# Score columns of W1 on GpSimd and VectorE in place of TensorE, in a two-layer graph attention kernel

## Chip, cores, metric

The program runs on all 8 cores of one Trainium2 chip. Each core has two of the 16 graphs of the batch; the cores don't talk to one another. The metric is the device time of the slowest core in microseconds (us), lower is better.

## What is computed

Two layers of graph attention over 1024 nodes with 512 features, 8 heads of 64, each with a residual and a layer norm. The reference, cut to what matters here (a layer of the first kind, a layer of the second kind, the chain):

```python
# layer 0, a additive attention vector, H=8 heads, d=64
Wh_r = leaky_relu((h @ W_r).reshape(B, H, N, d), 0.2)      # Wh_l alike, only its row score counts
e = Wh_l @ a + swapaxes(Wh_r @ a, 2, 3)
att = softmax(where(adj[:, None] > 0, e, NEG), axis=-1)
out = elu((att @ Wh_r).reshape(B, N, H * d))
# layer 1
h = einsum('bnf,hfo->bhno', x, W)                          # W: (8, 512, 64)
s1 = einsum('bhno,ho->bhn', h, a1)
s2 = einsum('bhno,ho->bhn', h, a2)
e = leaky_relu(s1[..., :, None] + s2[..., None, :], 0.2)
attn = softmax(where(adj[:, None] > 0, e, NEG), axis=-1)
out = einsum('bhnm,bhmo->bhno', attn, h)
# chain
x = layernorm(x + layer0(x, adj)); x = layernorm(x + layer1(x, adj))
```

## The kernel before

Each core works on B = 2 graphs of T = 8 tiles of 128 nodes; features come in KC = 4 chunks of 128. Every product is float32 in two parts: an operand is split into a rounded part (`hi`, by ScalarE) and the rest (`lo`, by VectorE), and a product is the sum of three matmuls.

**Layer 0.** For each tile of nodes, SyncE loads the transposed x (`load_xt`, line 466, a ring of four buffers, 256 KB each), ScalarE and VectorE split it (`split_x`), TensorE multiplies it by the split W_r (`project0`, lines 1163 to 1165, 12 matmuls), ScalarE applies the leaky slope (`leaky`, line 689). GpSimd multiplies the tile by the vector a (its own `leaky`, line 563) and VectorE reduces the product to 8 scores (`score`, line 892). When a graph has all 8 tiles, `top0`, `turn_top0`, `spread_top0` find the maximum of each head by way of TensorE, ScalarE takes the exponential, and for each head GpSimd multiplies Wh by it (line 571, into `xw`), ScalarE and VectorE split that (`weigh0`, lines 719 and 930, into `xs_sum`). ScalarE loads the adjacency matrix in tiles of 512 KB (`load_adj`, line 669, a ring of two) and VectorE turns each into a mask of 0 and 1 (`mask`, line 885; `at32` for the first graph, `at32b` for the second). `sum0` (line 1215) sums over neighbours: 16 groups of 16 matmuls for each graph. The first of a half graph waits for four xs_sum and all eight masks. VectorE divides (`divide0`), then elu, residual and norm, and x1 goes to memory.

**Layer 1.** x1 comes back, is turned, projected by W1 (`project1`). W1 is split too, and has 16 further columns, W1 a1 and W1 a2 for the eight heads, so that the projection delivers the scores with it. The layer's sums (`all1`, `sums1`) with gates on VectorE (line 1039) fill the time from 175 us on.

**W1's score columns, before.** SyncE loads W1 (`load_w1`, line 476, four transfers of W laid out by heads) and both vectors in one partition each (line 480). TensorE turns W1 in 16 transposes (`turn_w1`, line 1179) and the vectors (`turn_a`, line 1171), ScalarE copies the turned W1 out of PSUM (line 702), VectorE makes a matrix of the vectors by head (line 901, with `hsel` of GpSimd), and TensorE multiplies the two (`weigh_w1`, line 1187, plain float32). The result is split by `low_w1` (lines 706 and 906), W1 itself by `split_w1` (lines 694 and 896).

**What sets the order.** Each engine runs a list written out by hand (`ORDER`): names of steps with counts, taken in turn from the tables in `streams`. Engines meet at semaphores only. An engine that waits holds up all that stands behind it in its list, transfers that it issues too.

```python
def weigh_w1(_, k):
    if k == 0:
        pe.wait_ge(w1_t_ready, KC)
        pe.wait_ge(a_cols_ready, 1)
    for q in range(KC):
        mm = pe.matmul(ps_wa[:, k, :], w1_t[:, q, k * P:(k + 1) * P], a_cols[:, q, :, :].rearrange("p v h -> p (v h)"),
                       start=(q == 0), stop=(q == KC - 1))
```

## Time and profile before

| | |
|---|---|
| time, median of 3 runs | 387.38 us (386.67 to 387.97) |
| profiled execution: span of its slowest core (core 4) | 386.1 us |
| spans of the 8 cores | 382.3 to 386.1 us |
| TensorE matmul busy | 370.2 us, 96% |
| VectorE busy | 305.6 us, 79% |
| GpSimd busy | 263.3 us, 68% |
| ScalarE busy | 260.5 us, 67% |
| chain that ended last | TensorE 78%, VectorE 12%, DMA 6% |

The device time of the profiled execution is its span and the little that lies around it; the page gives the span alone. It is 1.3 us under the median of the runs. Busy times overlap. PE is TensorE, PEld its weight load, DVE VectorE, ACT ScalarE, POOL GpSimd, SP SyncE. A busy time says how full an engine was, the idle time before an instruction says who let it wait, and the chain of waits says which of these the end rested on.

### The profile page before, as it was taken

How to read it: one execution, taken by the hardware profiler on the slowest of the kernel's cores; microseconds unless marked ns; L12 is line 12 of the kernel's file. 1: busy time of each engine (PE TensorE's matmuls, PEld its weight loads, DVE VectorE, ACT ScalarE, POOL GpSimd, SP SyncE). 2: the span in 40 equal slices, each digit the busy share in tenths (PEclk: the TensorE clock that was granted, in tenths of full speed). 3: DMA queues.
4: the chain of work that ended last, by engine and by line, in shares of the span. 5: the costliest groups of instructions: out<-in, count | busy, mean ns of one | idle time of the engine just before them, and what ended most of it. 6: DMA issues, size and time to landing. Idle time of an engine off the chain costs nothing.

```text
span 386.1 us, 7919 instructions; the slowest of 8 cores (382.3 to 386.1 us)
## 1 busy us (share of the span) xinstructions
PE 370.2 (96%) x2827; PEld 356.4 (92%) x2827; DVE 305.6 (79%) x580; ACT 260.5 (67%) x737; POOL 263.3 (68%) x270
## 2 busy tenths in 40 slices
PE   8899999999999999999999999999999999999980
PEld 6688789999999998999999999999999999999980
DVE  2567688888868662338799889999999999998984
ACT  4455254065572764675667789699998888978994
POOL 2425377377826265533359799998998999988672
PEclk9999999999999999999999999999999999999996
DMA  7889757613468616321000000000000410000005
GB/s 191 222 190 248 223 146 203 180 40 109 110 201 235 220 55 180 96 67 43 2 2 2 3 0 3 0 2 3 1 2 29 145 48 27 31 29 19 11 29 190
DMA packets 19899, 34.11 MB, mean 88 GB/s; under 512 B 6034, under 2 KB 6034, under 8 KB 19860
## 3 DMA queue, kind: packets, MB, share of 16 engines
q1 hardware_dynamic: 17556, 25.21, 23.0%
q10 hardware_dynamic: 2304, 8.39, 7.5%
q8 instruction: 23, 0.38, 0.4%
q14 instruction: 16, 0.13, 0.1%
HBM read 25.20 MB, written 8.39 MB: 87 GB/s over the span
## 4 chain that ended last, share of the span: by engine, by line
PE 78%; DVE 12%; DMA 6%; issue 2%; ACT 1%; POOL 0%; ACTq 0%; DVEq 0%; POOLq 0%
PE ps_four L1312 14%; PE ps_pair L1288 13%; PE ps_y L1312 13%; PE ps_y L1215 8%; DVE gate L1039 6%; DMA hh<-adjT 5%; PE ps_pair L1215 4%; PE ps_four L1163 2%; PE ps_four L1165 2%; PE ps_four L1164 2%; PE ps_y L1239 2%; PE ps_y L1247 2%; PE ps_y L1246 2%; PE ps_y L1245 2%; PE ps_y L1241 2%; PE ps_y L1240 2%
## 5 line engine op out<-in xcount | busy, mean ns | idle before, releaser
L1039 DVE SCALAR_TENSOR_TENSOR gate<-ps_four,fac,at 128x512 fp32r<-128x512 f32 x256 | 172.0, 741 | 8.7 <-PE ps_y L1312 7.9
L1288 PE MATMUL ps_pair<-xs,at 128*128 128x260 f32 x512 | 72.4, 283 | 0.0
L1312 PE MATMUL ps_four<-xs,gate 128*128 128x260 f32 x512 | 68.4, 283 | 0.3 <-DVE gate L1039 0.3
L1312 PE MATMUL ps_y<-xs,gate 128*128 128x260 f32 x496 | 67.3, 282 | 0.0
L1288 PEld LDWEIGHTS ps_pair<-xs,at 128*128 128x128 f32 x512 | 66.8, 188 | 0.4
L1312 PEld LDWEIGHTS ps_four<-xs,gate 128*128 128x128 f32 x512 | 64.5, 188 | 0.7 <-DVE gate L1039 0.5
L1312 PEld LDWEIGHTS ps_y<-xs,gate 128*128 128x128 f32 x496 | 63.7, 188 | 0.5
L824 ACT ACTIVATE ax<-ps_pair,fac 128x130 f32<-128x130 f32 x128 | 40.4, 374 | 15.9 <-PE ps_pair L1288 15.7
L625 POOL TENSOR_TENSOR xs<-xw,xs 128x1040 fp32r<-128x1040 f32 x16 | 35.9, 2243 | 19.8 <-ACT xs L809 19.8
L642 POOL TENSOR_TENSOR ev<-ev,ax 128x520 f32<-128x520 f32 (+1 forms) x32 | 37.9, 1184 | 7.2 <-ACT ax L824 3.1
L639 POOL TENSOR_TENSOR ev<-ev 128x520 f32<-128x520 f32 (+1 forms) x32 | 35.0, 1095 | 2.7 <-ACT ev L845 2.6
L861 ACT ACTIVATE ev<-ev,rden 128x64 f32<-128x64 f32 x124 | 33.1, 357 | 2.6 <-DVE rden L1082 2.5
L571 POOL TENSOR_TENSOR xw<-wh,frp 128x520 f32<-128x520 f32 x16 | 19.6, 1239 | 20.4 <-ACT frp L712 13.5
L584 POOL TENSOR_TENSOR x_res<-x_res,rows_in 128x512 f32<-128x512 f32 x16 | 21.4, 1353 | 17.3 <-DMA x_res<-x 15.8
L737 ACT ACTIVATE x_res<-x_res,nbias,rstd 128x512 f32<-128x512 f32 x31 | 23.7, 809 | 12.5 <-DVE nbias L976 12.4
L563 POOL TENSOR_TENSOR rows_in<-wh,a_bc 128x512 f32<-128x512 f32 x16 | 20.5, 1298 | 16.6 <-ACT wh L689 8.9
L656 POOL TENSOR_TENSOR x_res<-x_res,ev 128x256 f32<-128x256 f32 (+1 forms) x32 | 23.1, 728 | 8.0 <-ACT ev L861 8.0
L842 ACT ACTIVATE ev<-ps_four,fac 128x130 f32<-128x130 f32 x64 | 22.0, 376 | 7.8 <-PE ps_four L1312 5.3
L680 ACT ACTIVATE xT_hi<-hh 128x512 fp32r<-128x512 f32 x16 | 10.1, 629 | 23.7 <-PE ps_four L1165 8.0
L619 POOL TENSOR_TENSOR xw<-hh,p 128x780 f32<-128x780 f32 x16 | 24.4, 1525 | 0.6
L879 DVE TENSOR_TENSOR xT_lo<-hh,xT_hi 128x512 fp32r<-128x512 f32 x16 | 14.4, 903 | 12.3 <-ACT xT_hi L680 12.2
L1163 PE MATMUL ps_four<-w,xT_hi 128*128 128x512 f32 x56 | 22.7, 406 | 1.0 <-DVE xT_lo L879 1.0
(168 smaller groups left out, 828.0 us busy)
## 6 DMA issues: line engine op xcount, KB each, us to landing
hh<-adjT ACTq DMA_DIRECT2D x16, 512.0 KB, 5.2
x_res<-x_scratch SPq DMA_DIRECT2D x24, 256.0 KB, 4.2
hh<-xT SPq DMA_DIRECT2D x16, 256.0 KB, 5.8
x_res<-x SPq DMA_DIRECT2D x16, 256.0 KB, 4.8
x_scratch<-x_res SPq DMA_DIRECT2D x16, 256.0 KB, 2.4
out<-x_res SPq DMA_DIRECT2D x16, 256.0 KB, 2.1
x_res<-W_r SPq DMA_DIRECT2D x4, 256.0 KB, 6.1
x_res<-W SPq DMA_DIRECT2D x4, 256.0 KB, 8.3
```

The costliest lines, as they stand in the source:

```text
L619: pool.tensor_tensor(xw[:, 0:S, :, :], hh[b][:, 0:S, h, :].unsqueeze(2).broadcast_to([P, S, 2, C]), p12[b][:, 0:S, :, h].unsqueeze(3).broa ...
L625: pool.tensor_tensor(xs[:, n % Q, :, 1:4:2, :], xw[:, :, :, :], xs[:, n % Q, :, 0:4:2, :].bitcast(F32), ALU.subtract).then_inc(xs_ready, 1)
L639: pool.tensor_tensor(e[:, :, 0:2, :], e[:, :, 0:2, :], e[:, :, 2:4, :], ALU.add).then_inc(ev2_ready, 1)
L642: pool.tensor_tensor(e[:, :, 0:2, :], e[:, :, 0:2, :], ax[n // 2 % 2][:, 0:tiles(m), head, :, :], ALU.add).then_inc(ax_added, 1)
L737: act.activation(r, r, ACT.Identity, scale=rstd[i][:, c:c + 1], bias=nbias[i][:, c:c + 1]).then_inc(normed, 1)
L824: ins = act.activation(ax[j % 2][:, i, e, :, :], ps_ax[:, e * 2 * C:(e + 1) * 2 * C].rearrange("p (a c) -> p a c", a=2), ACT.Copy, scale=f ...
L861: ins = act.activation(e[:, i, 3, 0:d], e[:, i, 2, 0:d], ACT.Copy, scale=rden[m % EV][:, i:i + 1])
L1039: ins = dve.scalar_tensor_tensor(out=gate[m % 2][:, u, :], in0=ps_b[m % 2], scalar=fac[b][:, 0, u, h:h + 1], in1=at32[:, u, half * NH:(hal ...
L1163: pe.matmul(y, hi[:, k, :], w0_hi[:, k, :], start=(k == 0), stop=False)
L1215: mm = pe.matmul(ps_sum[s % 3][:, 0:Q * C], at0[b][:, j, c * P:(c + 1) * P], xs0[:, j, part, g * Q:(g + 1) * Q, :], start=(j == 0 and part ...
L1288: mm = pe.matmul(ps_ax[:, 0:4 * C], at32[:, u, c * P:(c + 1) * P], xs[:, s:s + 2, u, 2:4, :].rearrange("p s a c -> p s (a c)"), start=(u = ...
L1312: mm = pe.matmul(gated_sum(M)[:, 0:4 * C], gate[m % 2][:, u, i * P:(i + 1) * P], xs[:, (b * H + h) % Q, u, :, :].rearrange("p a c -> p (a ...
```

## The change

The 16 score columns of W1 are computed elementwise: for each vector v and each chunk k of 128 rows GpSimd multiplies W1's chunk (rows in partitions, 512 columns) by the vector in all partitions, and VectorE reduces the 64 products of each head. That is 8 products (128x512) and 8 reductions (128x512 to 128x8). Gone are `turn_w1`, `turn_a`, `weigh_w1` on TensorE, the copies on ScalarE, `a_cols` and `hsel`. The host lays W1 out by rows and hands the vectors repeated over 128 partitions (`a_rows` 32 KB, `a12_rows` 512 KB). W1 and the vectors are staged in the upper half of `at32b`, so mask (1, 4) waits until W1 is split in both parts, and `load_w1` is issued two xT transfers later. All five lists are new.

```diff
     "tensor": (
-        "first0 project0*3 turn_w1*2 project0 turn_w1*2 turn_a project0*4 weigh_w1 project0 turn_top0 weigh_w1 "
-        "spread_top0 project0 weigh_w1 project0 weigh_w1 project0*2 sum0*2 project0 sum0*5 turn_top0 sum0 spread_top0 "
...
+        "first0 project0*8 turn_top0 project0 spread_top0 project0*4 sum0*3 project0 sum0*4 turn_top0 sum0 spread_top0 "
...
+            with ExitStack() as shared:
+                shared.enter_context(nc.sbuf_tensor("at32b_lower", [P, TH, N], F32))
+                w1_stage = shared.enter_context(nc.sbuf_tensor("w1_stage", [P, 2 * KC, D], F32))
             at32b = sb0("at32b", [P, T, N], F32R)
...
-        w1_raw = x_res[:, 0:KC, :]
-        w1_t = x_res[:, KC:2 * KC, :]
-        a12 = x_res[0:2, T, :]
+        w1_raw = w1_stage[:, 0:KC, :]
+        a12 = [w1_stage[:, KC + i, :] for i in range(2)]
+        w1_a = [w1_stage[:, KC + 2 + i, :] for i in range(2)]
...
             def load_w1(_, __):
                 for k in range(KC):
-                    sp.dma_start(w1_raw[:, k, :].rearrange("p (h o) -> p h o", h=H),
-                                 W[:, k * P:(k + 1) * P, :].rearrange("h p o -> p h o")).then_inc(w1_loaded, 16)
-                sp.wait_ge(w0_ready, KC)
-                for i, vec in enumerate((a1, a2)):
-                    sp.dma_start(a12[i:i + 1, :], vec.rearrange("h (o z) -> z (h o)", z=1)).then_inc(a12_loaded, 16)
+                    sp.dma_start(w1_raw[:, k, :], W_rows[k * P:(k + 1) * P, :]).then_inc(w1_loaded, 16)
+                for i in range(2):
+                    sp.dma_start(a12[i], a12_rows[:, i, :, :].rearrange("p h o -> p (h o)")).then_inc(a12_loaded, 16)
...
                 if m == 0:
-                    sp.wait_ge(w1_ready, 2)
                     sp.wait_ge(pick_ready, 1)
...
+            def weigh_w1(v, k):
+                n = v * KC + k
+                pool.wait_ge(w1_loaded, 16 * KC)
+                pool.wait_ge(a12_loaded, 32)
+                if n - 1 > 0:
+                    pool.wait_ge(wa_done, n - 1)
+                pool.tensor_tensor(w1_a[n % 2], w1_raw[:, k, :], a12[v], ALU.mult).then_inc(w1_a_ready, 1)
...
             def mask(b, u):
                 m = b * T + u
                 dve.wait_ge(adj_loaded[m % RING], 16 * (m // RING + 1))
+                if b == 1 and u == TH:
+                    dve.wait_ge(w1_ready, 2)
...
+            def sum_w1(v, k):
+                n = v * KC + k
+                dve.wait_ge(w1_a_ready, n + 1)
+                dve.tensor_reduce(wa[:, k, v, :], w1_a[n % 2].rearrange("p (h o) -> p h o", h=H), AX.X, ALU.add).then_inc(wa_done, 1)
...
-                if s == 0:
-                    dve.wait_ge(w1_ready, 2)
...
-                if s == 0:
-                    pe.wait_ge(w1_ready, 2)
```

**TensorE, at the first graph's maximum.** The rows are instructions of one engine in program order, of the kernel before:

```order
L1165 MATMUL ps_four<-w,xT_lo 128x512
L1197 MATMUL ps_pair<-ident,top_in 128x128
L1187 MATMUL ps_pair<-a_cols,x_res 128x16 x4
L1201 MATMUL ps_pair<-top_diag,ones_sq 128x8
L1163 MATMUL ps_four<-w,xT_hi 128x512
```

and of the change:

```order
L1151 MATMUL ps_four<-w,xT_lo 128x512
L1160 MATMUL ps_pair<-ident,top_in 128x128
L1149 MATMUL ps_four<-w,xT_hi 128x512
L1150 MATMUL ps_four<-w,xT_hi 128x512
L1151 MATMUL ps_four<-w,xT_lo 128x512
```

The product with `a_cols` stood between the turned maxima (line 1197, now 1160) and their spread (1201, now 1164); now a whole projection of 12 matmuls stands there, of which the last three rows are the first.

**GpSimd, from the first tile's scores to the first graph's weights.** `rows_in` is a tile times a, `w_stage` is W1 times a1 or a2, `xw` is Wh times the exponentials. Before:

```order
L563 TENSOR_TENSOR rows_in<-wh,a_bc 128x512 x8
L571 TENSOR_TENSOR xw<-wh,frp 128x520 x4
L563 TENSOR_TENSOR rows_in<-wh,a_bc 128x512 x2
L571 TENSOR_TENSOR xw<-wh,frp 128x520 x3
L563 TENSOR_TENSOR rows_in<-wh,a_bc 128x512
L571 TENSOR_TENSOR xw<-wh,frp 128x520
L563 TENSOR_TENSOR rows_in<-wh,a_bc 128x512 x5
L571 TENSOR_TENSOR xw<-wh,frp 128x520 x2
L584 TENSOR_TENSOR x_res<-x_res,rows_in 128x512
```

The change:

```order
L546 TENSOR_TENSOR rows_in<-wh,a_bc 128x512 x6
L555 TENSOR_TENSOR w_stage<-w_stage 128x512
L546 TENSOR_TENSOR rows_in<-wh,a_bc 128x512
L555 TENSOR_TENSOR w_stage<-w_stage 128x512
L546 TENSOR_TENSOR rows_in<-wh,a_bc 128x512
L555 TENSOR_TENSOR w_stage<-w_stage 128x512 x5
L562 TENSOR_TENSOR xw<-wh,frp 128x520 x2
L546 TENSOR_TENSOR rows_in<-wh,a_bc 128x512 x2
L562 TENSOR_TENSOR xw<-wh,frp 128x520 x4
L546 TENSOR_TENSOR rows_in<-wh,a_bc 128x512 x2
L562 TENSOR_TENSOR xw<-wh,frp 128x520 x2
```

Seven of the eight products of W1 stand ahead of the first `xw`, the first two of them ahead of the seventh and eighth `rows_in`. Up to the sixth `xw` there are two `rows_in` in both.

**VectorE, where the first graph's aggregation begins.** `at32b` is a mask of the second graph, `x_res<-ps_y` a divide, `wa` the reduced columns. Before:

```order
L930 TENSOR_TENSOR xs_sum<-xw,xs_sum 128x8x65 x2
L885 TENSOR_SCALAR at32b<-hh 128x1024 x2
L879 TENSOR_TENSOR xT_lo<-hh,xT_hi 128x512
L930 TENSOR_TENSOR xs_sum<-xw,xs_sum 128x8x65 x2
L892 TENSOR_REDUCE frp<-rows_in 128x8
L940 RECIPROCAL rden_0<-ps_y 128x4
L942 TENSOR_TENSOR x_res<-ps_y,rden_0 128x4x64
L940 RECIPROCAL rden_1<-ps_y 128x4
L942 TENSOR_TENSOR x_res<-ps_y,rden_1 128x4x64
L892 TENSOR_REDUCE frp<-rows_in 128x8
L885 TENSOR_SCALAR at32b<-hh 128x1024 x2
```

The change:

```order
L918 TENSOR_TENSOR xs_sum<-xw,xs_sum 128x8x65 x2
L874 TENSOR_SCALAR at32b<-hh 128x1024
L926 RECIPROCAL rden_0<-ps_y 128x4
L928 TENSOR_TENSOR x_res<-ps_y,rden_0 128x4x64
L881 TENSOR_REDUCE frp<-rows_in 128x8 x2
L874 TENSOR_SCALAR at32b<-hh 128x1024
L926 RECIPROCAL rden_1<-ps_y 128x4
L928 TENSOR_TENSOR x_res<-ps_y,rden_1 128x4x64
L885 TENSOR_TENSOR w<-w_stage,w 128x4x512
L874 TENSOR_SCALAR at32b<-hh 128x1024
L926 RECIPROCAL rden_2<-ps_pair 128x4
L928 TENSOR_TENSOR x_res<-ps_pair,rden_2 128x4x64
```

The split of W1 (`w<-w_stage`) stood ahead of all masks of the first graph and now comes between the first divides; the fifth and sixth `xs_sum` come ahead of the first mask of the second graph instead of behind two.

## Rows read from the trace of the kernel before

**Rows 1.** Busy time of the engines by stage of core 4, us (x instructions).

```profile
0.00:58.60 58.60, 54.93 (x262) 44.71 (x263) 35.86 (x49) 26.55 (x44) 25.39 (x34) 1.00 0.77 205
56.70:93.40 36.70, 36.17 (x279) 34.87 (x279) 32.57 (x72) 14.49 (x26) 25.01 (x23) 1.00 0.44 123
```

**Rows 2.** Timeline of VectorE: start, duration, line, operation, count, idle time before.

```profile
56.71 3.01 DVE L885 TENSOR_SCALAR at32b<-hh 128x1024 fp32r<-128x1024 int32 x2
...
92.04 1.30 DVE L930 TENSOR_TENSOR xs_sum<-xw,xs_sum 128x520 fp32r<-128x520 f32 x2
```

**Rows 3.** Timeline of TensorE at the starts that the sum uses.

```profile
14.94 0.50 PE L1163 MATMUL ps_four<-w,xT_hi 128*128 128x512 f32 x1 [1.03 <-DVE xT_lo L879]
...
45.34 0.39 PE L1201 MATMUL ps_pair<-top_diag,ones_sq 128*128 128x8 f32 x2 [0.88 <-DVE top_diag L914]
...
58.62 4.04 PE L1215 MATMUL ps_y<-xs_sum,at 128*128 128x260 f32 x32
...
93.60 2.10 PE L1215 MATMUL ps_y<-xs_sum,at32b 128*128 128x260 f32 x16
```

**Rows 4.** Chain of waits, in order of time: start, duration, what.

```profile
24.48 0.24 PE ps_four L1163
...
27.27 0.87 PE ps_y L1179 x8
28.14 0.34 PE ps_pair L1171 x4
...
48.62 0.80 PE ps_pair L1187 x8
```

**Rows 5.** Timeline of GpSimd around its first xw products.

```profile
46.56 2.17 POOL L571 TENSOR_TENSOR xw<-wh,frp 128x520 f32<-128x520 f32 x2 [6.70 <-ACT frp L712]
...
56.33 2.85 POOL L571 TENSOR_TENSOR xw<-wh,frp 128x520 f32<-128x520 f32 x2 [0.70 <-DVE xs_sum L930]
```

**Rows 6.** Groups of VectorE by line, 56.7 to 93.4 us: busy, mean ns, idle before.

```profile
L885 DVE TENSOR_SCALAR at32b<-hh 128x1024 fp32r<-128x1024 int32 x8 | 9.0, 1144 | 2.2 <-DMA hh<-adjT 2.2
L930 DVE TENSOR_TENSOR xs_sum<-xw,xs_sum 128x520 fp32r<-128x520 f32 x9 | 6.0, 691 | 0.0
L892 DVE TENSOR_REDUCE frp<-rows_in 128x8 f32<-128x512 f32 x7 | 4.7, 676 | 0.3 <-POOL rows_in L563 0.3
L942 DVE TENSOR_TENSOR x_res<-ps_y,rden 128x256 f32<-128x256 f32 x10 | 4.2, 424 | 0.3
...
L879 DVE TENSOR_TENSOR xT_lo<-hh,xT_hi 128x512 fp32r<-128x512 f32 x1 | 0.7, 679 | 0.0
```

**Rows 7.** Groups by line over the first 80 us.

```profile
L563 POOL TENSOR_TENSOR rows_in<-wh,a_bc 128x512 f32<-128x512 f32 x16 | 20.5, 1298 | 16.6 <-ACT wh L689 8.9 <-DVE frp L892 7.6
...
L689 ACT ACTIVATE wh<-ps_four 128x512 f32<-128x512 f32 x16 | 9.1, 588 | 3.2 <-PE ps_four L1165 2.1 <-DVE at L885 1.0
...
L896 DVE TENSOR_TENSOR w<-x_res,w 128x2048 fp32r<-128x2048 f32 x1 | 2.5, 2491 | 0.4 <-ACT w L694 0.4
...
L906 DVE TENSOR_TENSOR w<-ps_pair,w 128x64 fp32r<-128x64 f32 x1 | 0.2, 207 | 0.0
```

**Rows 8.** Timeline of SyncE: issues of W1 and of its vectors.

```profile
8.69 7.60 SPq L476 DMA_DIRECT2D x_res<-W  x4
16.33 2.54 SPq L480 DMA_DIRECT2D x_res<-a  x2
```

**Rows 9.** DMA issues of the page: KB each, median us to landing.

```profile
hh<-adjT ACTq DMA_DIRECT2D x16, 512.0 KB, 5.2
...
x_res<-W SPq DMA_DIRECT2D x4, 256.0 KB, 8.3
```

**Rows 10.** Timeline of VectorE and GpSimd, a mask alone and one beside GpSimd.

```profile
35.63 0.69 DVE L885 TENSOR_SCALAR at<-hh 128x1024 fp32r<-128x1024 int32 x1
...
38.86 1.54 DVE L885 TENSOR_SCALAR at<-hh 128x1024 fp32r<-128x1024 int32 x1
...
37.06 2.80 POOL L563 TENSOR_TENSOR rows_in<-wh,a_bc 128x512 f32<-128x512 f32 x2 [3.85 <-DVE frp L892]
```

More of the change, by code:

```diff
@@ L125, in streams @@
         "pick": [(0, 0)],
-        "turn_w1": [(0, k) for k in range(KC)],
         "spread_top0": batches,
@@ L162, in streams @@
         "project0": [(0, 2), (0, 3), (0, 4), (0, 5), (0, 6), (0, 7), (1, 0), (1, 1), (1, 2), (1, 3), (1, 4), (1, 5), (1, 6), (1, 7)],
-        "weigh_w1": [(0, k) for k in range(KC)],
+        "weigh_w1": [(v, k) for v in range(2) for k in range(KC)],
+        "sum_w1": [(v, k) for v in range(2) for k in range(KC)],
         "sum0": [(b, (g, t)) for b in range(B) for g in range(2) for t in range(T)],
@@ L169, in streams, with program @@
     }
-def program(nc, xT, x, adjT, W_r, a, W, a1, a2, out, x1_d):
+def program(nc, xT, x, adjT, W_r, a_rows, W_rows, a12_rows, out, x1_d):
     B, N, D = x.shape
-    H, _, d = W.shape
+    H, d = a12_rows.shape[2:]
     T = N // P
@@ L211, in program @@
         a_bc = sb("a_bc", [P, d], F32)
-        hsel = sb("hsel", [P, KC, H], F32)
         frp = sb("frp", [P, 2, H, T], F32)
@@ L290, in program @@
         emin = [ps_four[:, i, :] for i in range(3)]
[L291 to L293 removed]
+        wa_cols = wa[:, :, :, :].rearrange("p k v h -> p k (v h)")
         ps_turn = [ps_xt, ps_four[:, 3, :].rearrange("p (k n) -> p k n", k=KC)]
@@ L656, in add1 @@
                 pool.tensor_tensor(r, r, ev[m % EV][:, 0:tiles(m), 3, 0:d], ALU.add).then_inc(res_ready, 1)
-            run("gpsimd", {"leaky": leaky, "weigh0": weigh0, "narrow": narrow, "elu": add_elu,
+            run("gpsimd", {"leaky": leaky, "weigh_w1": weigh_w1, "weigh0": weigh0, "narrow": narrow, "elu": add_elu,
                  "scale0": lambda b, g: scale_of_norm(b * TH + g),
@@ L864, in _ @@
             run("scalar", {"load_adj": load_adj, "load_w0": load_w0, "split_x": split_x, "leaky": leaky, "split_w1": split_w1, "pick": pick_heads,
-                 "turn_w1": turn_w1, "low_w1": low_w1, "spread_top0": weigh_start,
+                 "low_w1": low_w1, "spread_top0": weigh_start,
                  "weigh0": weigh0, "elu": elu, "norm0": norm0, "norm1": norm1, "split_x1": split_x1, "scores1": scores1,
@@ L1113, in stats1 @@
                 statistics((B + b) * T + t, x_res[:, slot(b, t), :])
-            run("vector", {"load_w0": load_w0, "split_x": split_x, "mask": mask, "score": score, "split_w1": split_w1, "turn_a": turn_a, "low_w1": low_w1, "top0": top0,
+            run("vector", {"load_w0": load_w0, "split_x": split_x, "mask": mask, "score": score, "split_w1": split_w1, "sum_w1": sum_w1, "low_w1": low_w1, "top0": top0,
                  "turn_top0": lambda b, _: turn_top(b), "turn_top1": lambda b, _: turn_top(B + b), "spread_top0": spread_top0,
@@ L1315, in sums1 @@
                 mm.then_inc(gated, 1)
-            run("tensor", {"first0": first0, "project0": project0, "turn_a": turn_a, "turn_w1": turn_w1, "weigh_w1": weigh_w1, "turn_top0": lambda b, _: turn_top(b), "turn_top1": lambda b, _: turn_top(B + b),
+            run("tensor", {"first0": first0, "project0": project0, "turn_top0": lambda b, _: turn_top(b), "turn_top1": lambda b, _: turn_top(B + b),
                  "spread_top0": lambda b, _: spread_top(b), "spread_top1": lambda b, _: spread_top(B + b), "sum0": sum0,
```

78 lines of the change are left out of this document (20 added, 58 removed), and 105 rows, old and new, of the table ORDER.

## Prediction

> **What bounds the kernel now.** I read the spans and granted clocks of the cores first (382.3 to 386.1 us; the slowest is followed), then the busy time of the engines by stage, the chain of waits, and the timelines of the four compute engines over the first 95 us. In the stage rows [rows 1] TensorE is busy 54.93 of the first 58.60 us at a granted clock of 1.00, that is at 2.4 GHz, and the chain of waits runs through its matmuls almost everywhere; over the whole span it is busy 370.2 of 386.1 us. So a microsecond of TensorE work taken out ahead of the first aggregation is worth a microsecond, as long as the other engines bring their part forward as well. The row to distrust is the second of [rows 1]: from 56.7 to 93.4 us VectorE is busy 32.57 of 36.70 us. There it stands close behind TensorE: its twelfth xs_sum ends at 92.04 + 1.30 = 93.34 us [rows 2], and TensorE's first sum of the second batch starts at 93.60 [rows 3] with no idle time ahead. That sum waits for just this xs_sum. Any lead of TensorE beyond VectorE's lead is lost there.
>
> **What leaves TensorE.** The chain shows the W1 pieces [rows 4]: the 16 transposes are two pieces of 0.87 = 1.74 us (one row stands here), turning a1 and a2 is 0.34, the four products weigh_w1 are 0.80 each = 3.20. Together 5.3 us, all on the path. Beside that one stall ends: spread_top0 waited 0.88 us (line 1201 at 45.34, [rows 3]) for VectorE's two small steps after turn_top0, with only a weigh_w1 between. The new list puts a whole project0 between them, and one project0 lasts 27.27 - 24.48 = 2.79 us [rows 4]. Whole gain on TensorE alone: **6.2 us**.
>
> **Where TensorE would then be.** project0 of tile 2 starts at 14.94 in both [rows 3]: its wait of 1.03 us is for xT_lo, behind which nothing of W1 stands. Nine project0 and turn_top0, 0.3, then bring spread_top0 to 14.94 + 9 x 2.79 + 0.3 = 40.4 instead of 45.34. Four more project0 bring the first sum0 to 40.4 + 0.2 + 11.2 = 51.8 instead of 58.62. It needs four xs_sum and eight masks. GpSimd's first xw product started at 46.56 [rows 5], 1.2 us after the spread, so now at 41.6; the fourth ends, with two leaky products between, some 8 to 9 us later, and ScalarE and VectorE add 1.4: about 51 to 52. The first sum0 can start near its time.
>
> **VectorE, the term that decides.** In program order the piece from the first mask of the second batch to the twelfth xs_sum loses one xT_lo (0.68), two xs_sum (2 x 0.69), one score reduction (0.68) and one divide (0.42, with a short reciprocal some 0.6): 3.3 us [rows 6]. It gains split_w1 (2.49), one sum_w1 and low_w1 (0.21) [rows 7]. sum_w1 has no row; the score reduction reads the same 128x512 into 128x8 in 0.68, and I take that, bounds 0.42 (the divide, half the data) and 1.14 (the mask, twice the data and slowed). Gained 3.4, so the piece stays as long as it was. What counts is when it starts. Ahead of it now stand the fifth and sixth xs_sum, which need the sixth xw product. From the first to the sixth xw GpSimd took 46.56 to 56.33 + 2.85 = 59.18, that is 12.6 us, for six xw and two leaky products; the new list has the same eight there. So 41.6 + 12.6 = 54.2, and 1.4 for the last copy and subtraction: about 55.6, where before it was 56.71 [rows 2]. From there the piece lasts at most 36.6 us, as before, and at least 32.6 plus 0.6 if VectorE waits for nothing. The sum0 of the second batch then starts between 55.6 + 33.2 = 88.8 and 92.2 instead of 93.60: a gain of 1.4 to 4.8, against 93.60 - 6.2 = 87.4 if only TensorE counted. My 55.6 takes all of GpSimd's gaps as they were; some of them were waits for xs_sum behind masks that now come later, so the upper part is likelier. I take **3.9 us**.
>
> **The rest of the edits.** weigh_w1 on GpSimd is 8 products of 128x512, like leaky at 1.30 us [rows 7]: 10.4 us. Seven stand between leaky products and the first xw, where GpSimd waited 6.70 us in one piece [rows 5]. Tile 7 is projected at 14.94 + 6 x 2.79 = 31.7; with ScalarE's copy (0.59) and its leaky product it is through at 33.6, the score at 34.3, where turn_top0 wants it at 37.3. Five weigh_w1 then end at 40.1, before 41.6. If that cover were gone, the xw products and the first sum0 would come later one for one. W1 and the vectors must have landed before the first weigh_w1, by the same count (tile 5) at 28.0. SyncE issued W1 and the vectors from 8.69 in 7.60 and 2.54 us [rows 8]; with long rows I take 0.4 for a transfer, so all six (the vectors are now 0.5 MB) are issued by 20 and land, at the 8.3 us median of W [rows 9], near 28: GpSimd may wait a microsecond, TensorE doesn't, by the 3 us of slack above. The xT transfers queued behind them on SyncE go out earlier than now. a_bc by rows, hsel gone and the four copies of turn_w1 gone from ScalarE: off the path, since TensorE waits for none of the three engines there. The masks stand on a ring of two transfers of 512 KB, 5.2 us each [rows 9]; mask (1, 4), which now waits for both parts of W1, comes some 14 us into VectorE's piece, low_w1 some 10: nothing. SyncE issues the x rows behind pick, which ScalarE reaches near 72; they land some 5 us later, about when the first elu is added: nothing, at worst 1 us. Late lists: from 94 on all moves with TensorE, and the engines have the same work in another order. I put nothing on it, bounds 1 us either way.
>
> **Sum.** 386.1 - 3.9 = 382.2 us of span. The profiled execution stands 1.3 us under the median of the three runs, 387.38, which covers what lies around the span; so **383.5 us**.
>
> **The port, row and rule.** A mask took 0.69 us alone (35.63) and 1.54 beside a leaky product of GpSimd (38.86, GpSimd 37.06 to 39.86) [rows 10]. The masks of the second batch averaged 1.144 [rows 6]. The score reductions beside the same products stayed at 0.68 on average. So a product of GpSimd can cost VectorE up to 0.85 us, and the change puts eight more of them there. If every one fell on a mask or a split in VectorE's way, that is 8 x 0.85 = 6.8 us.
> The Trainium skill (SBUF — State Buffer, "SBUF: two separate sides") says that VectorE and GpSimd share one port pair as an exclusive lock, so that a GpSimd instruction and a VectorE one in a two-port mode or with two SBUF inputs block each other for a whole instruction. By that rule the step moves work from an engine without a shared port to the two that share one, and the sum would be that of the last rival, 389.7; the mask and the score rows agree with it.
>
> **Rivals.**
> (a) Likeliest, 0.52: VectorE's piece caps the gain at 2.5 to 5.2 us: 382.2 to 384.9.
> (b) 0.20: the whole TensorE saving arrives, since VectorE starts its piece earlier than 55.6 and waits for no transfer: 387.4 - 6.2 = 381.2. For it: VectorE idled 4.1 us in that piece. Against it: it was already just in time.
> (c) 0.19: VectorE's piece starts at 56.7 as before, the late lists cost 1 us, or a transfer lands late (the adjacency ring, or x rows behind pick): the lead is gone by 93, and 386.4 to 388 results. That is also what happens if the change does not do what it says, because the removed matmuls only turn into a wait of sum0 for xs_sum.
> (d) 0.09, slower: the port. All eight products collide: 6.8 us on the way of xT_lo and masks, against 6.2 gained, and in the second piece the first two narrow steps of GpSimd, which the new list moves there, slow two masks by 0.85 each: 387.4 + 0.6 + 1.7 = 389.7. It decides from the seventh collision on (6.2 / 0.85 = 7.3). Against it: in 0 to 58.6 us VectorE is busy only 35.86 [rows 1], and the reductions among its work don't collide.
>
> **Numbers.** A difference of 0.3% (1.2 us) is about what a measurement of this kernel can tell from none. Faster takes (a), (b) and a fifth of (c): 0.76. Same takes most of (c): 0.15. Slower is (d): 0.09. The range leaves out (d) and the far ends: 380.7 (all of the 6.2 and half a microsecond from the end) to 386.6.
>
> **What would show it.** First sum0 at 51.5 to 53 us, spread_top0 near 40.5 without a wait: right on TensorE. The wait ahead of the first sum0 of the second batch, or of a sum0 shortly before it, released by VectorE, 1 to 4 us: right on the cap; no such wait and that sum at 87 to 88: (b). Masks and xT_lo of 1.5 us in the first 50 us beside weigh_w1, TensorE waiting for xT_lo: (d). TensorE waiting for xs_sum at 52 by more than 3 us, or GpSimd waiting for the vectors past 31 us, makes the forecast wrong.

## The result, and the profile after

The changed kernel takes 402.31 us (median of four runs, 400.36 to 408.05; in the longest one die ran disturbed, and the comparison leaves it out); the kernel before took 387.5 beside it. The ratio is 1.0375 [1.0339, 1.0411], so the change costs **14.5 us**. 383.5 was forecast. The profiled execution took 400.93 us; its slowest core, followed here, spans 399.1 us against 386.1.

TensorE is busy 370.9 us, as long as before (370.2), although it has 2775 matmuls instead of 2827. On this core, part of that time is at a lower clock. VectorE went from 305.6 to 323.7 us, GpSimd from 263.3 to 279.0.

Three landmarks place the loss. The first sum of the second batch starts at 98.91 us instead of 93.60 (+5.3); the first projection of layer 1 at 132.85 instead of 125.86 (+7.0); the last aggregation matmul ends at 386.9 instead of 375.2 (+11.7); the tail adds the last 1.3. The core followed before was the latest of its eight at 93.60 (90.12 to 93.60). The changed kernel's eight cores stand at 98.40 to 101.17, so the median core loses 7.0 us there. The first sum of the first batch has hardly moved (56.37 to 59.02 before, 56.48 to 59.91 now): the stretch between the two sums lasted 33.8 to 35.0 us on every core and now lasts 41.3 to 42.2.

The stages of the changed kernel, cut where [rows 1] cut those of before (busy us and instructions of TensorE, its weight loads, VectorE, ScalarE, GpSimd; then granted clock, DMA share, GB/s):

```profile
0.00:57.60 57.60, 51.05 (x211) 39.58 (x211) 40.61 (x53) 23.68 (x38) 34.49 (x37) 0.97 0.71 197
61.57:97.24 35.67, 30.71 (x240) 29.41 (x238) 33.53 (x68) 12.09 (x22) 26.96 (x23) 1.00 0.41 120
98.91:132.85 33.94, 33.94 (x268) 33.79 (x269) 26.05 (x69) 17.47 (x31) 22.87 (x26) 0.95 0.58 154
```

In the first stage TensorE was busy 54.93 of 58.60 us [rows 1]; now 51.05 of 57.60. The work is gone, but the stage is only 1.0 us shorter. In the second stage it was busy 36.17 of 36.70; now 30.71 of 35.67. VectorE's piece there lasted 35.67 us, inside the 33.2 to 36.6 that were forecast; its start was not, 61.57 instead of 55.6.

TensorE's waits, with the engine and instruction that ended them in the bracket:

```profile
36.17 0.50 PE L1149 MATMUL ps_four<-w,xT_hi 128*128 128x512 f32 x1 [1.98 <-DVE xT_lo L866]
51.50 0.50 PE L1149 MATMUL ps_four<-w,xT_hi 128*128 128x512 f32 x1 [1.64 <-DVE xT_lo L866]
57.60 0.28 PE L1176 MATMUL ps_y<-xs_sum,at 128*128 128x260 f32 x1
75.02 0.39 PE L1176 MATMUL ps_y<-xs_sum,at 128*128 128x260 f32 x1 [1.75 <-DVE x_res L928]
79.05 0.33 PE L1160 MATMUL ps_pair<-ident,top_in 128*128 128x128 f32 x1 [1.84 <-DVE top_in L908]
98.91 3.68 PE L1176 MATMUL ps_y<-xs_sum,at32b 128*128 128x260 f32 x16 [1.98 <-DVE x_res L928]
```

The row at 57.60 is the first sum0. spread_top0 starts at 43.49, without a wait as forecast, but 3.1 us later than forecast, although the project0 of tile 2 began at 13.41, 1.5 us ahead of the 14.94 that the forecast counts from. GpSimd's first xw follows at 44.56 (46.56 [rows 5]), but its sixth ends at 59.48, after 14.9 us instead of 12.6. So the first xw is 3.0 us later than forecast, the eight steps take 2.3 us longer, and VectorE's piece starts another 0.7 later: together the 6.0. The wait at 98.91 is for VectorE as forecast, though for a divide (x_res, 98.34 to 98.76) and not for the xs_sum, which ended at 97.24.

TensorE's waits grouped by what they waited for, 12 to 99 us (total, times, longest):

```profile
PE ps_four L1149 <- DVE xT_lo L866: 4.7, 6, 2.0
PE ps_y L1176 <- DVE x_res L928: 3.7, 2, 2.0
PE ps_pair L1160 <- DVE top_in L908: 1.8, 1, 1.8
PE ps_pair L1176 <- DVE x_res L928: 1.1, 1, 1.1
PE ps_four L1149 <- ACT wh L680: 0.3, 1, 0.3
```

That is 11.6 us, of which 6.6 stand behind the first sum0; before it was 1.0 + 0.9 + 0.5 = 2.4 over the same part. So TensorE lost 9.2 us to waits, saved 5.3 us of matmuls, and lost some 1.7 us to its clock (next table): +5.6, against the +5.3 measured at 98.91. Ahead of the wait at 36.17 VectorE and GpSimd look like this:

```profile
31.67 0.67 DVE L881 TENSOR_REDUCE frp<-rows_in 128x8 f32<-128x512 f32 x1
32.34 0.69 DVE L890 TENSOR_REDUCE wa<-w_stage 128x8 f32<-128x512 f32 x1
32.95 1.50 DVE L874 TENSOR_SCALAR at<-hh 128x1024 fp32r<-128x1024 int32 x1
34.37 1.75 DVE L866 TENSOR_TENSOR xT_lo<-hh,xT_hi 128x512 fp32r<-128x512 f32 x1
...
32.70 1.20 POOL L546 TENSOR_TENSOR rows_in<-wh,a_bc 128x512 f32<-128x512 f32 x1 [0.40 <-ACT wh L680]
33.86 3.41 POOL L555 TENSOR_TENSOR w_stage<-w_stage 128x512 f32<-128x512 f32 x2
```

The mask takes 1.50 us beside a score product and the product of W1 behind it, xT_lo 1.75 beside a product of W1: 0.69 and 0.68 alone. The reductions stay at 0.67 to 0.69 beside the same products. Over the kernel xT_lo averages 1.06 us instead of 0.90.

Granted clock in 2 us windows (length, TensorE busy and matmuls, clock, DMA share, GB/s):

```profile
36.00:38.00 2.00, 1.83 (x7) 0.90 0.63 230
38.00:40.00 2.00, 2.00 (x6) 0.50 0.57 160
...
98.00:100.00 2.00, 1.09 (x5) 0.76 0.32 121
100.00:102.00 2.00, 2.00 (x12) 0.50 0.85 259
104.00:106.00 2.00, 2.00 (x19) 1.00 0.85 120
```

0.50 is 1.2 GHz. After the waits of 1.98 us at 36.17 and at 98.91, a stretch runs at that level: the sum at 98.91 takes 3.68 us for 16 matmuls, the next one 2.12. In 10 us windows the clock is 0.88 and 0.95 from 30 to 50 us, and 0.95 and 0.88 from 90 to 110; it was 1.00 in all of these before. At 10 us each that is 1.7 + 1.7 = 3.4 us of full-speed work lost. The second half fits the stage from 98.91 on, which lasts 33.94 us for what took 32.26 (125.86 - 93.60).

The same waits don't always bring this. Cores 4, 5 and 6 have both of them (on core 4, 1.94 us before 36.18 and 2.17 before 98.40), and their clock stays 1.00 in all four windows; their spans are 395.5 to 397.0, against 399.1 here. So a lower clock goes with some 3 us of the slowest core's span, and most of the loss is there without it. What decides whether it falls is not shown here.

### The profile page after: what moved, and what is told of

It reads as the page before. It is cut to its first block and busy times, and to the rows that moved or that the text cites. A ratio compares the mean times of both kernels' runs of the same rounds, so it can differ in the third digit from the quotient of the medians.

```text
span 399.1 us, 7825 instructions; the slowest of 8 cores (395.5 to 399.1 us)
## 1 busy us (share of the span) xinstructions
PE 370.9 (93%) x2775; PEld 354.0 (89%) x2775; DVE 323.7 (81%) x587; ACT 260.6 (65%) x733; POOL 279.0 (70%) x275
## 5 line engine op out<-in xcount | busy, mean ns | idle before, releaser
L1249 PE MATMUL ps_pair<-xs,at 128*128 128x260 f32 x512 | 74.3, 287 | 1.1 <-ACT ax L811 0.9
L1273 PE MATMUL ps_y<-xs,gate 128*128 128x260 f32 x496 | 66.3, 282 | 0.0
L1273 PEld LDWEIGHTS ps_y<-xs,gate 128*128 128x128 f32 x496 | 62.9, 188 | 0.4
L610 POOL TENSOR_TENSOR xw<-hh,p 128x780 f32<-128x780 f32 x16 | 24.4, 1523 | 14.9 <-ACT p L762 14.0
L848 ACT ACTIVATE ev<-ev,rden 128x64 f32<-128x64 f32 x124 | 32.2, 350 | 2.9 <-DVE rden L1068 2.9
L1149 PE MATMUL ps_four<-w,xT_hi 128*128 128x512 f32 x56 | 23.6, 422 | 5.0 <-DVE xT_lo L866 4.7
L1176 PE MATMUL ps_y<-xs_sum,at32b 128*128 128x260 f32 x176 | 24.1, 297 | 2.0 <-DVE x_res L928 2.0
L1176 PEld LDWEIGHTS ps_y<-xs_sum,at32b 128*128 128x128 f32 x176 | 23.1, 201 | 2.2 <-issue 2.2
L866 DVE TENSOR_TENSOR xT_lo<-hh,xT_hi 128x512 fp32r<-128x512 f32 x16 | 16.9, 1059 | 9.7 <-ACT xT_hi L671 9.7
```

The costliest lines, as they stand in the source:

```text
L610: pool.tensor_tensor(xw[:, 0:S, :, :], hh[b][:, 0:S, h, :].unsqueeze(2).broadcast_to([P, S, 2, C]), p12[b][:, 0:S, :, h].unsqueeze(3).broa ...
L848: ins = act.activation(e[:, i, 3, 0:d], e[:, i, 2, 0:d], ACT.Copy, scale=rden[m % EV][:, i:i + 1])
L1176: mm = pe.matmul(ps_sum[s % 3][:, 0:Q * C], at0[b][:, j, c * P:(c + 1) * P], xs0[:, j, part, g * Q:(g + 1) * Q, :], start=(j == 0 and part ...
L1249: mm = pe.matmul(ps_ax[:, 0:4 * C], at32[:, u, c * P:(c + 1) * P], xs[:, s:s + 2, u, 2:4, :].rearrange("p s a c -> p s (a c)"), start=(u = ...
L1273: mm = pe.matmul(gated_sum(M)[:, 0:4 * C], gate[m % 2][:, u, i * P:(i + 1) * P], xs[:, (b * H + h) % Q, u, :, :].rearrange("p a c -> p (a ...
```

## Experiments

Times below are differences to the kernel before, (ratio - 1) x 387.4 us, with their 95% intervals. "Old lists" are the orders of the kernel before, "late lists" the parts of the orders from layer 1 on.

**1. late_new and late_old: the late lists alone, and the change without them.** The edit is in the tables only: from each engine's first split_x1 (GpSimd's first weigh1, SyncE's first load_x1) on, a kernel gets the late lists of the other one, and keeps its own front.

> The kernel before, with the late lists of the change; front and computation as before. Theory A: 387.4 + 6 = 393.4 us. Theory B: 387 to 388.5 us.

> The changed kernel, its lists of layer 1 (from each engine's first split_x1, GpSimd's first weigh1 and SyncE's first load_x1 on) replaced by those of the kernel before; the front stays. Theory A (the late lists themselves cost the 4.7 us that TensorE loses between its first project1 and its last sum, and the 1.3 us of tail): 396 us. Theory B (layer 1 is longer because the front ends late or lies otherwise, and any list would lose there): 401 to 403 us.

late_new: ratio 1.0162 [1.0143, 1.0181], +6.3 us [5.5, 7.0]. late_old: 1.0281 [1.0247, 1.0315], +10.9 [9.6, 12.2], so 3.6 under the change. late_new came out where Theory A put it (393.4), so the lists themselves cost time. late_old, at 398, lies between the theories (396, and 401 to 403), so they carry 3.6 of the 6.0 us that layer 1 and the tail lost in the change. The traces show it by position. TensorE's waits in the changed kernel:

```profile
240.47 0.47 PE L1232 MATMUL ps_four<-s_rows,pick 128*128 128x512 f32 x1 [1.12 <-DVE gate L1025]
...
300.94 0.48 PE L1249 MATMUL ps_pair<-xs,at 128*128 128x260 f32 x2 [0.61 <-ACT ax L811]
```

and in late_new, with the old front:

```profile
142.52 0.52 PE L1224 MATMUL ps_four<-ident,x_res 128*128 128x128 f32 x3 [1.48 <-DVE xT_lo L986]
...
233.68 0.47 PE L1270 MATMUL ps_four<-s_rows,pick 128*128 128x512 f32 x1 [1.15 <-DVE gate L1038]
...
294.19 0.48 PE L1287 MATMUL ps_pair<-xs,at 128*128 128x260 f32 x2 [0.67 <-ACT ax L823]
```

The same two waits stand in both, 6.8 us apart: TensorE's first project1 starts 8.4 us earlier in late_new (124.44), and the wait at 142.52 takes 1.5 of that back. late_old has none above 0.2 us from its first project1 on. The fit to the front matters too: on the old front the late lists cost 6.3, of which 1.48 is a wait for xT_lo that the change does not have there.

**2. late_tensor: TensorE's late list alone.**

> The kernel before, with only TensorE's list of layer 1 taken from the change; the other engines keep theirs. late_new, with all five lists, cost 6.3 us, of which its trace shows waits of TensorE of 1.48 (xT_lo), 1.15 (gate), 0.67 and 0.32 us (ax). If TensorE's own order asks too early: 4 us or more over before. If it is the order of VectorE, ScalarE and GpSimd that brings gates, ax and xs later: within 1.5 us of before, or another pattern of waits.

1.0667 [1.0638, 1.0696], +25.8 us. By its number the first expectation came true (4 us or more), but the size is far beyond what either had in view: 15.4 us of waits for ax in 14 pieces, then VectorE waits 20.6 us for the aggregations in turn. The lists of five engines belong together, and half a set says nothing about which engine's order is at fault. That stays open.

**3. old_front and no_products: the computation on the old order, and the new order without the computation.** old_front runs the changed computation on the old lists, except that one project0 still stands ahead of spread_top0: TensorE's W1 steps are struck, and

```diff
 "gpsimd": 
-leaky*8 weigh0*4
+leaky*3 weigh_w1 leaky weigh_w1 leaky weigh_w1 leaky weigh_w1 leaky weigh_w1 leaky weigh_w1*3 weigh0*4
 "tensor": 
-turn_top0 spread_top0 project0
+turn_top0 project0 spread_top0
```

with the eight sum_w1 among VectorE's first steps. no_products strikes weigh_w1 and sum_w1 from the changed kernel.

> The changed computation (columns by GpSimd and VectorE, the new layouts) on the order of the kernel before: TensorE's W1 steps are taken out, the products stand between and behind GpSimd's first eight score products, the sums behind them on VectorE, W1 and its split early as before. If the new lists are at fault and the computation is not: 381 to 385 us. If the products and sums themselves slow xT_lo and the masks wherever they stand in the front (the shared port): first sum0 not before 56 us, and 387 to 394 us.

> The changed kernel without the eight products on GpSimd and their eight sums on VectorE (the score columns of W1 are zero, so layer 1 computes with scores of zero; the amount of all other work stays). If products and sums cause the waits of TensorE for xT_lo, first sum0 comes at 52 to 53.5 us instead of 57.6, and the time falls by 5 to 7 us, to 395 to 397. If the new order of the other steps causes them: first sum0 stays past 56 us and the time falls by under 2 us, to over 400.

old_front: 1.0228 [1.0210, 1.0245], +8.8 us; first sum0 at 65.83. That is 2 us past the dearer expectation: the computation is dear on the old order too. no_products: 1.0213 [1.0186, 1.0240], +8.3, which is 6.2 under the change; first sum0 at 56.17, later than expected, in an execution whose third projection began 2.6 us later (16.01 instead of 13.41), behind a wait of 1.55 us for ScalarE's xT_hi at 8.03 (53.96 to 56.24 over the eight cores). So the time fell as the first expectation said, and its landmark was missed by 1 to 3 us. The products and sums cost about 6 us where the change puts them, and 8.3 us are there without them. Where the new order costs time can be read off: the stretch from the first sum0 to the first sum of the second batch lasts 38.9 to 39.5 us on every core of no_products, against 33.7 in old_front and 33.8 to 35.0 before.

```profile
56.17 0.36 PE L1177 MATMUL ps_y<-xs_sum,at 128*128 128x260 f32 x1 [0.34 <-DVE at L875]
...
95.07 0.36 PE L1177 MATMUL ps_y<-xs_sum,at32b 128*128 128x260 f32 x1 [1.99 <-DVE x_res L929]
```

TensorE waits there for VectorE's divides, as in the change.

**4. ceiling, only_products, only_sums, swap: the parts on the old order.** ceiling is old_front without products and sums (score columns zero), the other two put one of them back. swap is the kernel before with one step exchanged:

```diff
-turn_top0 weigh_w1 spread_top0 project0
+turn_top0 weigh_w1 project0 spread_top0
```

> As old_front, but without the eight products and the eight sums (score columns of zero): TensorE's W1 pieces are gone and nothing stands in their place, on the order of the kernel before. Theory V (VectorE's second piece caps the gain whatever the columns cost, the term that the prediction rests on): first sum0 near 52 us, and 382.5 to 384.5 us. If nothing caps: 381.2 us. Theory O (what costs 8.6 us in old_front is not products and sums but the edited order, split_w1 beside the score products, or the new loads): 386 us or more.

> As old_front, with the eight products on GpSimd but without their eight sums on VectorE: their price is what GpSimd does to VectorE and to itself. Theory P (the shared port carries most of the 8.6 us): 5 us or more above ceiling. Theory S (the sums ahead of xT_lo on VectorE carry it): under 2 us above ceiling.

> As old_front, with the eight sums on VectorE at the same places (of W1's own rows, so they wait for no product) but without the products. Theory P: under 2 us above ceiling, since a sum is 0.67 us and never slowed. Theory S: 5 us or more above ceiling. If both alone are cheap and only together cost 8 us or more, it is the handing to and fro over two buffers that costs.

> The kernel before, with one project0 moved ahead of spread_top0 on TensorE, behind the weigh_w1 that stood there, and nothing else: the stall of 0.88 us of the prediction by itself. If a stall on TensorE in front is worth its time: 386.5 us. If VectorE's second piece caps: 387.2, no difference to be measured.

ceiling: 1.0069 [1.0043, 1.0095], +2.7 us, although TensorE has 5.3 us less to do and nobody anything more; of its theories only O fits. only_products: 1.0194 [1.0155, 1.0233], +7.5, that is 4.8 above ceiling, just under what Theory P asked. only_sums: 1.0066 [1.0045, 1.0087], +2.6: nothing above ceiling, as P says. swap: 1.0088 [1.0063, 1.0113], **+3.4**, for a step meant to end a stall of 0.88; neither expectation had it dearer than before. In ceiling the exchange reads:

```profile
46.69 0.29 PE L1167 MATMUL ps_pair<-top_diag,ones_sq 128*128 128x8 f32 x2
...
50.05 0.47 PE L1152 MATMUL ps_four<-w,xT_hi 128*128 128x512 f32 x1 [3.07 <-ACT wh L683]
```

The stall is gone, and a wait of 3.07 us stands behind it (2.17 in swap). On ScalarE the copy wh that frees project0's buffer is behind the exponential of spread_top0 and behind the first xs_sum, and these wait for TensorE's spread. What was put off came back as a wait.

The price of the products, in only_products (VectorE, then GpSimd):

```profile
34.35 1.27 DVE L879 TENSOR_SCALAR at<-hh 128x1024 fp32r<-128x1024 int32 x1 [0.43 <-DMA hh<-adjT]
35.54 1.68 DVE L871 TENSOR_TENSOR xT_lo<-hh,xT_hi 128x512 fp32r<-128x512 f32 x1
37.15 1.78 DVE L879 TENSOR_SCALAR at<-hh 128x1024 fp32r<-128x1024 int32 x1
...
33.33 1.74 POOL L559 TENSOR_TENSOR w_stage<-w_stage 128x512 f32<-128x512 f32 x1
35.03 1.65 POOL L550 TENSOR_TENSOR rows_in<-wh,a_bc 128x512 f32<-128x512 f32 x1
36.63 1.74 POOL L559 TENSOR_TENSOR w_stage<-w_stage 128x512 f32<-128x512 f32 x1
```

Both sides pay: VectorE's steps go from 0.68 to between 1.3 and 1.8 us, GpSimd's from 1.2 to 1.7. The reductions, which are all that only_sums adds, never take over 0.69 us in any of these traces.
The Trainium skill (SBUF — State Buffer, "SBUF: two separate sides") says that on trn2 a tensor_reduce never contends for the shared port pair, while a tensor_tensor with both inputs in SBUF contends with GpSimd's reads; the rows agree.

**5. memsets: GpSimd occupied, but reading nothing.**

```diff
-pool.tensor_tensor(w1_a[n % 2], w1_raw[:, k, :], a12[v], ALU.mult)
+pool.memset(w1_stage[:, :, :].rearrange("p a b -> p (a b)")[:, 2752:4096], 0.0)
```

> As only_products, but each product on GpSimd is a memset of 128x1344 (about 1.25 us by the row of 128x1024 at 0.95) at the same place: GpSimd is as long occupied but reads nothing. Theory P (the 5.1 us of only_products over ceiling come from xT_lo and masks slowed by the products): under 1.5 us over ceiling, with xT_lo and masks beside memsets at 0.68 us. Theory G (they come from GpSimd's own time, ahead of its score products): 4 us or more over ceiling.

1.0125 [1.0095, 1.0156], +4.8 us, 2.2 above ceiling: between the two expectations. It does not separate them, because masks are slowed by memsets too:

```profile
35.08 1.22 DVE L879 TENSOR_SCALAR at<-hh 128x1024 fp32r<-128x1024 int32 x1 [2.25 <-DMA hh<-adjT]
...
41.20 2.45 DVE L879 TENSOR_SCALAR at<-hh 128x1024 fp32r<-128x1024 int32 x1 [1.02 <-DMA hh<-adjT]
...
34.54 1.22 POOL L559 MEMSET w_stage<- 128x1344 f32 x1
...
41.89 4.29 POOL L559 MEMSET w_stage<- 128x1344 f32 x3
```

So at most 2.2 of the 4.8 us are GpSimd's own time; the rest, 2.6 us with intervals of over 1 us on each side, goes with what the products read.

A term that the runs of parts 3 to 7 share is TensorE's clock. From 10 to 60 us, on the slowest core of before, half_adj (part 7), ceiling_tight (part 6), only_products and tight (part 6), in this order (TensorE busy and matmuls, clock, DMA share, GB/s):

```profile
10.00:60.00 50.00, 48.09 (x240) 1.00 0.79 211
10.00:60.00 50.00, 47.03 (x219) 1.00 0.68 179
10.00:60.00 50.00, 44.60 (x176) 0.90 0.85 218
10.00:60.00 50.00, 40.27 (x158) 0.91 0.75 210
10.00:60.00 50.00, 43.30 (x166) 0.90 0.73 213
```

A clock of 0.90 over 50 us is up to 5 us of full-speed work lost. All eight cores of before and half_adj keep 1.00. In ceiling five are at 0.97, in ceiling_tight they range from 0.90 to 1.00, in memsets from 0.90 to 0.97, and in only_products, old_front and tight from 0.90 to 0.93. So part of the price of the products, and of every wait in these kernels, is paid through the clock. No run separates the two: the prices in this document are those of the collisions or waits with what the clock did after them.

**6. ceiling_tight and tight: spread_top0 back behind turn_top0.** The edit is that of swap, undone, in ceiling and in old_front.

> As ceiling (no W1 work on TensorE, no products, no sums), but with spread_top0 right behind the first turn_top0 again, as in the kernel before. Theory C (the first sum0 hangs on the chain turn_top0, spread_top0, GpSimd's xw products and xs_sum, not on TensorE's amount of work, and one project0 ahead of spread_top0 holds that chain up): first sum0 at 55.5 to 57.5 us, and 2 to 3.5 us less than ceiling, 386.5 to 388. Theory M (transfers of the adjacency through the ring of two set the front): no change against ceiling, 389 to 390.

> As old_front (the full computation of the change on the order of the kernel before), with spread_top0 right behind the first turn_top0. Theory C: 2 to 3.5 us less than old_front, 392.3 to 394. Theory M: 395 to 396.

ceiling_tight: 1.0008 [0.9982, 1.0033], +0.3 us, 2.4 under ceiling. tight: 1.0148 [1.0119, 1.0177], +5.7, 3.1 under old_front. In time Theory C came true twice, but with all W1 work off TensorE the kernel is only as fast as before. In the profiled ceiling_tight, one of its longer executions (390.54 of 387.33 to 390.67), first sum0 stands at 56.63, 56.88 and 57.08 on three cores, inside Theory C's range, and at 59.18 to 62.26 on the other five; the slowest core decides the time. VectorE's waits for transfers on that core, 0 to 60 us, and ScalarE behind them:

```profile
DVE at L877 <- DMA hh<-adjT: 7.0, 5, 2.6
```

```profile
38.66 6.14 ACTq L663 DMA_DIRECT2D hh<-adjT  x2
44.89 0.63 ACT L674 ACTIVATE xT_hi<-hh 128x512 fp32r<-128x512 f32 x1 [6.45 <-DVE at L877]
```

Before it was one such wait of 1.6 us on the core followed (0.8 to 4.0 us over the eight). The mask waits for its 512 KB; ScalarE may issue the next transfer of the ring only behind that mask, and its xT_hi, which TensorE needs, stands behind the issue. The eight cores order roughly by these waits: 0.7 us and 56.63 on core 4, 3.1 and 57.08 on core 3, 6.5 and 59.18 on core 2, 7.0 and 62.26 on core 7. Core 6, with 3.0 and 60.37, doesn't fit, and it had a clock of 0.94 from 10 to 60 us. On core 7 the clock is in it as well: its project0 behind spread_top0 at 47.64 run at 1.2 GHz until 53.8, which costs some 2.7 us. Core 2 kept 1.00, so the waits alone delay it by 2 us or more against cores 1 and 3.

**7. half_adj, before_half_adj, no_vectors, rows_only: are the transfers the other bound?** half_adj is ceiling_tight, and before_half_adj the kernel before, with

```diff
-act.dma_start(adj_in[m % RING], adjT[b, :, u, :])
+act.dma_start(adj_in[m % RING][:, 0:NH], adjT[b, :, u, 0:NH])
```

and a mask that takes these columns twice. no_vectors is ceiling_tight without the transfers of a12. rows_only is the kernel before with `a` and W1 laid out by the host:

```diff
-sp.dma_start(w1_raw[:, k, :].rearrange("p (h o) -> p h o", h=H),
-             W[:, k * P:(k + 1) * P, :].rearrange("h p o -> p h o"))
+sp.dma_start(w1_raw[:, k, :], W[k * P:(k + 1) * P, :])
```

> As ceiling_tight, but each adjacency transfer of the front brings only the first 512 of its 1024 columns (256 KB, not 512), and the mask takes them twice: the second half of the nodes gets the first half's edges, with as much work everywhere else. Theory M (VectorE's masks, and behind them ScalarE's xT_hi, wait for these transfers, and that eats the 5.3 us taken from TensorE): the waits of masks for the transfer (7.0 us in five in ceiling_tight) go below 2 us, first sum0 before 57 us, and 3 to 5 us less than ceiling_tight. Theory C (the chain of score, spread, xw, xs_sum): under 1 us less.

> The kernel before, with the halved adjacency transfers of half_adj and nothing else changed (TensorE forms the W1 columns). It is the control: if the transfers and TensorE's W1 work cover each other in the kernel before, halving the transfers alone gives little (386 to 387, TensorE being the bound) and half_adj's gain is that of the removed W1 work, 2.5 us or more. If the halved transfers are what is faster, whatever TensorE does: 384 to 385, as half_adj.

> As ceiling_tight, without the two transfers of the score vectors (2 x 256 KB, one adjacency tile's bytes), which nothing there reads. Theory M: 1 to 2.5 us less than ceiling_tight. Theory C: no change.

> The kernel before, with the vector a laid out per partition and W1 by rows by the host, and nothing else: TensorE still forms the columns, all lists as before. If the transfers in the front (DMA share 0.97 from 30 to 40 us) bound anything: 1 us or more faster, under 386.2. If they are hidden: 387 to 387.5.

| | adjacency whole | adjacency halved |
|---|---|---|
| W1 columns on TensorE | 1 | 0.9994 [0.9977, 1.0011] |
| columns gone, nothing instead | 1.0008 [0.9982, 1.0033] | **0.9927 [0.9899, 0.9954]** |

Each edit alone gives nothing, both together 2.8 us [1.8, 3.9]. In half_adj no mask of any core waits for a transfer, the clock stays at 1.00, and first sum0 starts at 54.53 (52.85 to 54.77 over the cores). That is two bounds that cover each other: in the front of the kernel before, TensorE's W1 pieces ran while the adjacency came in. The runs halve the bytes; whether a deeper ring would do the same is not shown. Even so only about half of the 5.3 us arrives: TensorE idles 54.53 - 49.23 = 5.3 us of half_adj's first stage, where the kernel before had 3.67, among them 0.8 us before spread_top0 and 1.7 for xT_lo. no_vectors (1.0012 [0.9995, 1.0029]) gains nothing either, so it was not those 0.5 MB; its slowest core still waits 6.5 us for transfers in five pieces, the others 0.9 to 5.7. And rows_only (1.0001 [0.9981, 1.0022]) shows that the layout by itself neither helps nor harms.

**8. late_old_tight and split_first: what holds the new front.** late_old_tight is late_old with spread_top0 behind turn_top0 again. split_first moves four xT_lo of VectorE ahead, for instance

```diff
-score split_x sum_w1 score sum_w1 mask split_x score*2
+score split_x sum_w1 score split_x sum_w1 mask score*2
```

> As late_old (the changed kernel with the old lists of layer 1), with spread_top0 right behind the first turn_top0. If one project0 between the two holds up GpSimd and everything behind it in the new front as in the old one (2.4 us between ceiling and ceiling_tight): 1.5 to 3 us less than late_old, 395 to 396.5. If the new front is bound by VectorE, which is busy 9.82 of 10 us from 30 to 40: no change, 398.

> The changed kernel, with four of VectorE's xT_lo steps of the front (tiles 9, 12, 13 and 14 of the sixteen) put one or two steps earlier, ahead of sums, masks and xs_sum; no other step moves. If the waits of TensorE for xT_lo (4.7 us in six) come from the order in which VectorE takes its work: 1.5 to 3 us less than the changed kernel, 399.5 to 401. If they come from VectorE being full there, what is put off is then waited for: no change, 401.5 to 403.

late_old_tight: 1.0310 [1.0282, 1.0337], no less than late_old. split_first: 1.0350 [1.0318, 1.0382], 1.0 under the change with intervals that overlap: no difference shown. In its trace the wait of 1.98 us before 36.17 is gone, and others stand in its place, the longest 2.26 us for ScalarE's wh before 48.88.

Both expectations fall on the side of "VectorE is full there": moving one step only chose which wait was seen. From 30 to 40 us VectorE is busy 9.82 of 10 us in the change and 7.55 before. That no other arrangement helps is argued from this, not shown.

No version that computes the same beat the kernel before: half_adj, the only faster one, halves the adjacency and leaves the score columns out.

## Why the prediction was wrong

The steps add up: 0.3 (columns off TensorE, nothing instead: ceiling_tight) + 5.4 (products and sums on the old order: tight) + 5.2 (the new front order: late_old over tight) + 3.6 (the late lists) = 14.5 us. Each carries an interval of 1 to 2 us, the clock's part, and the order in which the steps are taken. Against the steps of the forecast:

- **"So a microsecond of TensorE work taken out ahead of the first aggregation is worth a microsecond, as long as the other engines bring their part forward as well."** This failed first: the condition was taken as met. 54.93 of 58.60 us busy was read as the bound. It was one of two: the adjacency transfers through a ring of two were about as late, with DMA at a share of 0.77 [rows 1] and one wait of VectorE for them on the core followed. The prediction names the ring and adds nothing for it, but for a late transfer in rival (c). The saving of 5.3 us turned into a loss of 0.3 [-0.7, 1.3], and with halved transfers into a gain of 2.8. In the change itself no mask waits for a transfer from 0 to 60 us on any core: there the products and the order are later than the transfers, and cover that bound again.
- **The stall of 0.88 us at spread_top0**, counted as a gain. The step that removes it costs 3.4 us in the kernel before and 2.4 in ceiling. The spread was followed from its TensorE side only; GpSimd's first product, ScalarE's queue and the next project0 wait for it. In the new front itself it decides nothing (late_old_tight).
- **weigh_w1, put into the place "where GpSimd waited 6.70 us in one piece"**, cost 0. Measured 4.8 us on the old order. There five stand between score products, not in that wait; in the change two do, and the next two, from 33.86, meet the mask of 32.95 and the xT_lo of 34.37. They slow xT_lo and masks; TensorE waits 5.8 us for xT_lo in only_products, and its clock falls to 0.91. GpSimd also waited 3.5 us for sum_w1 in the change, which the sum had at nothing, but the first xw came no later for it: it started 1.1 us after the spread, before 1.2.
- **sum_w1 and the other reductions, cost 0**: right by themselves (only_sums, -0.1). With the products old_front is 1.3 above only_products, with intervals that overlap.
- **First sum0 at 51.8**: measured 57.60. **VectorE's piece**: its length was right (35.67 us), and so was that VectorE decides the second batch, though by a divide that ended 1.5 us behind the xs_sum that was named. Its start was 6.0 us late, and so was everything behind it. The fifth and sixth xs_sum, which the new order puts ahead of it, waited for an xw chain that was itself late, 3.0 us from the spread and 2.3 from its own steps.
- **Loads of W1 and the vectors, rows layout: 0**: right (rows_only; SyncE issued the six in 3 us from 15.25, and GpSimd did not wait for them).
- **"Late lists: ... I put nothing on it, bounds 1 us either way."** Wrong in size: 3.6 us in the change, 6.3 on the old front. "All moves with TensorE" took for granted that a new order is as good as the old.
- **Rival (d)** had the right mechanism and mark, masks and xT_lo of 1.5 us beside weigh_w1 with TensorE waiting for xT_lo. Its chance of 0.09 was argued from VectorE's idle share, and its 389.7 lacked the other three terms. It priced each collision at 0.85 us and charged VectorE alone; GpSimd loses 0.5 us as well where it is the one held up, and TensorE's clock often falls after the waits. Its own sum turns at the eighth collision, not the seventh: seven make 5.95 us, under the 6.2.
- **Taken for granted without a word: TensorE stays at 2.4 GHz.** All cores of the kernel before did from 10 to 60 us. The forecast and its rivals have no term for what happens when waits break up the stretch; it is up to 5 us on one core in tight, and 3.4 us on the core followed in the change.

The new front's 5.2 us have a place. On the median core, late_old reaches the first sum0 4.6 us earlier than tight (58.2 against 62.8), and then takes 40.6 to 43.5 us to the second batch where tight takes 33.9 to 34.8. What of it is due to split_w1 (2.83 us at 66.20, among the first divides), to the order of masks and xs_sum, or to the lower clock is not settled; two rearrangements only excluded single steps.

## What to carry to other kernels

An engine that is busy 94% of a stage is not shown to be its bound. Ask of every other resource how late it would be if that engine had nothing to do. Begin with the slot ring of the transfers, since its issue instructions sit in the queues of engines on which others wait. Look at all cores, because the slowest one sets the time. And strike the work without a replacement before rewriting it: the run that bounds the gain from above is the cheapest. A stall in front of a small instruction is not free time if a chain over three engines hangs on that instruction. A change that comes with new orders must be priced as two changes. Where TensorE is to wait more often, put a clock term into the sum.
